# Splitting the experts' weights on GpSimd, with a new order of the early steps

**Profiler page.** One profiled execution on the slowest core, in us unless ns is written; L12 is line 12 of the kernel. 1 busy time (PEld: TensorE's weight loads), 2 busy tenths in 40 slices (PEclk: granted clock), 3 DMA queues, 4 the chain that ended last, 5 costly groups with the idle time before them and its releaser, 6 DMA issues.

```text
span 1121.7 us, 20999 instructions
## 1 busy us (share of the span) xinstructions
PE 959.5 (86%) x6008; PEld 856.3 (76%) x6008; DVE 799.8 (71%) x2461; ACT 643.4 (57%) x1219; POOL 545.2 (49%) x552
## 2 busy tenths in 40 slices
PE   2756579989999899999999999999998988799940
PEld 1546468989998777877878787878878888799940
DVE  5887888665578677798887878786667765455853
ACT  4222146546776678576767676867455555477720
POOL 1177655540277437760505050505052677777772
PEclk9877799999999999999999999999899999899985
DMA  9311233234455211110101010101212333433765
GB/s 373 123 47 53 88 89 105 93 118 135 125 166 147 74 43 45 50 38 3 38 3 37 1 39 1 39 1 39 58 44 58 84 92 87 126 111 109 235 200 188
DMA packets 65150, 98.24 MB, mean 88 GB/s; under 512 B 14000, under 2 KB 48432, under 8 KB 64368
## 3 DMA queue, kind: packets, MB, share of 16 engines
q1 hardware_dynamic: 47760, 61.34, 17.7%
q0 software_dynamic: 17280, 35.56, 10.1%
HBM read 51.36 MB, written 49.48 MB: 90 GB/s over the span
## 4 chain that ended last, share of the span: by engine, by line
PE 64%; DVE 17%; issue 7%; ACT 5%; POOL 3%; DMA 2%; SPq 2%; POOLq 0%; DVEq 0%; ACTq 0%
PE accs L509 4%; PE rp L509 4%; PE rp L623 4%; PE accs L511 4%; PE accs L510 4%; PE rp L510 4%; PE rp L511 4%; PE rp L625 4%; PE rp L624 4%; PE m L515 3%; PE rp L567 3%; PE rp L568 3%; PE rp L613 3%; POOL ys L1388 3%; PE accs L641 3%
## 5 line engine op out<-in xcount | busy, mean ns | idle before, releaser
L1364 POOL DMA_INDIRECT xs<-xn,idx x256 | 259.2, 1013 | 378.8 <-DVE idx L1111 278.0
L1409 POOL DMA_INDIRECT yg<-ys,row x128 | 131.7, 1029 | 113.2 <-DMA ys<-yo 66.9
L1388 POOL DMA_INDIRECT ys<-v_lf,ids x156 | 150.9, 967 | 65.1 <-issue 43.6
L1215 DVE TENSOR_TENSOR es_l<-rp,es_h 128x256 fp32r<-128x256 f32 x156 | 65.9, 422 | 119.3 <-ACT u L817 118.9
L898 ACT ACTIVATE ua<-rp 128x1024 f32<-128x1024 f32 x64 | 65.5, 1024 | 119.6 <-PE rp L511 118.6
L623 PE MATMUL rp<-wb,es_h 128*128 x312 | 115.3, 369 | 9.4 <-issue 7.7
L808 ACT ACTIVATE es_h<-rp 128x256 fp32r<-128x256 f32 x156 | 59.6, 383 | 107.5 <-PE rp L625 101.8
L509 PE MATMUL accs<-a_h,v_h 128*128 128x512 f32 x256 | 105.6, 413 | 6.4 <-DVE gate L1324 4.5
L511 PE MATMUL accs<-a_l,v_h 128*128 128x512 f32 x256 | 102.7, 401 | 0.0
L510 PE MATMUL accs<-a_h,v_l 128*128 128x512 f32 x256 | 102.4, 400 | 0.0
L625 PE MATMUL rp<-wb,es_h 128*128 x312 | 101.9, 327 | 0.0
(11 more groups left out here) (211 smaller groups left out, 2848.5 us busy)
## 6 DMA issues: line engine op xcount, KB each, us to landing
xld<-xs SPq DMA_DIRECT2D x78, 130.0 KB
xld<-xs SPq DMA_DIRECT2D x78, 128.0 KB
ys<-yo SPq DMA_DIRECT2D x78, 128.0 KB, 2.1
yz<-ys SPq DMA_DIRECT2D x32, 256.0 KB, 4.3
X<-x SPq DMA_DIRECT2D x8, 512.0 KB, 16.6
xs<-xn,idx POOLq DMA_INDIRECT x256
out<-X SPq DMA_DIRECT2D x16, 256.0 KB, 3.1
ys<-v_lf,ids POOLq DMA_INDIRECT x156, 2.5
```

The lines of the kernel that those rows point to most:

```text
L1364: gp.indirect_dma_start(out=xs[g.k], out_offset=at, in_=xn_tile(i, t, g.width), in_offset=None)\
L1388: gp.indirect_dma_start(out=ys[TILES[f][m][0].k], out_offset=at, in_=tile(leaving(m), k), in_offset=None)\
L1409: gp.indirect_dma_start(out=yg[:, at % 4, q, j, :], out_offset=None, in_=ys[g.k], in_offset=place)\
```

**Old kernel.**

- median of three runs: 1124.31 us (1121.58 to 1124.97)
- profiled execution: 1123.53 us
- its span: 1121.7 us
- PE busy: 959.5 us (86%)
- DVE busy: 799.8 us (71%)
- ACT busy: 643.4 us (57%)
- POOL busy: 545.2 us (49%)
- mean granted PE clock: 0.948 of full speed

**Computes.**

```python
def ffn(x):                        # x: layernormed, T x 128
    scores = softmax(x @ gate_w.T)             # 8 experts
    idx = top_k(scores + gate_b, 2)
    rw = scores where chosen, else 0
    h = silu((x @ w1[e] + b1[e]) * (x @ w3[e] + b3[e]))     # 176 wide
    y = sum_e rw[:, e] * (h @ w2[e] + b2[e])
    return y + shared_expert(x)

x = x + 0.5 * ffn(layernorm(x))
x = x + attention(layernorm(x))    # squared-relu scores, gate, W_out
x = x + 0.5 * ffn(layernorm(x))
```

**Patch.** The subtraction that folds the biases into the experts' up weights (`last_e`) and the one that leaves their low part (`low_e`) go from VectorE to GpSimd; ScalarE waits on a semaphore of its own for the first (`moved_e`). In the slot table, `high_e` goes from 8 to 10, `high_down` from 10 to 14, and attention's five weight steps from 15..22 to 20..27. In the preparation of the first mixture, `prefix` stands in front of `down` in slot 17, and `place` in front of `residual` in slot 18.

```diff
--- before.py
+++ after.py
@@ -90,7 +90,7 @@
 PREP = [
     dict(stats0=0, stats1=1, rstd=2, root=3, norm0=6, norm1=7, turn0=7, split0=8, turn1=8, split1=9, logits=10, third_a=10,
          third=11, shift=11, first_a=11, silu=12, times_a=12, rest=12, third_b=13, act_a=13, softmax=13, times_b=13,
-         act_b=14, order=14, rank=15, select=16, down=17, prefix=17, residual=18, place=18,
+         act_b=14, order=14, rank=15, select=16, prefix=17, down=17, place=18, residual=18,
          weights=19),
     dict(stats0=0, stats1=2, rstd=4, root=5, norm0=7, turn0=8, norm1=8, split0=9, turn1=10, split1=11, logits=12, shift=13,
          silu=14, third_a=15, softmax=15, order=16, third=16, first_a=16, rank=16, times_a=17, rest=18, select=18, prefix=18,
@@ -108,7 +108,7 @@
 
 PARTS_QK = (1, 0, 3), (0, 0, 5), (0, 1, 7), (1, 1, 7)
 EXP_START = 50
-WEIGHTS = dict(last_a=0, high_a=1, low_a=3, last_e=6, high_e=8, high_down=10, low_e=12, norm_s=15, fold_s=16, bias_s=17, high_s=18, low_s=22)
+WEIGHTS = dict(last_a=0, high_a=1, low_a=3, last_e=6, high_e=10, low_e=12, high_down=14, norm_s=20, fold_s=21, bias_s=22, high_s=23, low_s=27)
 
 
 def group_of(i):
@@ -408,7 +408,7 @@
         collected = [sem(f"collected{k}") for k in range(SUM_RING)]
         info_done, second_done, sum_done = sem("info_done"), sem("second_done"), sem("sum_done")
         out_stored = sem("out_stored")
-        init_done, cast_done, moved, w_hi = sem("init_done"), sem("cast_done"), sem("moved"), sem("w_hi")
+        init_done, cast_done, moved, moved_e, w_hi = (sem(k) for k in ("init_done", "cast_done", "moved", "moved_e", "w_hi"))
         wa_ready, we_ready, w2_ready, ws_ready, lnf_done = (
             sem(k) for k in ("wa_ready", "we_ready", "w2_ready", "ws_ready", "lnf_done"))
         norm, route, xsum, tabs = Tick(sem("norm")), Tick(sem("route")), Tick(sem("xsum")), Tick(sem("tabs"))
@@ -735,7 +735,7 @@
                     act_fn(gw[:, 0:E], ra[:, A_GATE:A_GATE + E], ACT.Copy)
                     act_fn(sbw_h[:], ra[:, A_REST:A_REST + P], ACT.Copy).then_inc(w_hi, 1)
                 elif name == "high_e":
-                    act.wait_ge(moved, 2)
+                    act.wait_ge(moved_e, 1)
                     act_fn(columns(0, UP), re[:].rearrange("p (e w) -> p e w", w=UP), ACT.Copy).then_inc(w_hi, 1)
                 elif name == "high_down":
                     act.wait_ge(w2_loaded, 16)
@@ -976,12 +976,6 @@
                     low(gw[:, E:], ra[:, A_GATE:A_GATE + E], gw[:, 0:E])
                     low(wb[:, SHARED + W_UL:SHARED + W_UL + UP], ra[:, 0:UP], wb[:, SHARED:SHARED + UP])
                     low(sbw_l[:], ra[:, A_REST:A_REST + P], sbw_h[:]).then_inc(wa_ready, 1)
-                elif name == "last_e":
-                    dve.wait_ge(we_loaded, 32)
-                    v.tensor_tensor(re[:], re[:], le[:], ALU.subtract).then_inc(moved, 1)
-                elif name == "low_e":
-                    dve.wait_ge(w_hi, 2)
-                    low(columns(W_UL, UP), re[:].rearrange("p (e w) -> p e w", w=UP), columns(0, UP)).then_inc(we_ready, 1)
                 elif name == "norm_s":
 
                     v.tensor_scalar(lnf[:, 0:P - 1], first[:, K_FOLD:K_FOLD + P - 1], c(C_LNS), None, ALU.mult)
@@ -1354,7 +1348,13 @@
             last.then_inc(init_done, 1)
 
             def weights(name):
-                pass
+                if name == "last_e":
+                    pool.wait_ge(we_loaded, 32)
+                    gp.tensor_tensor(re[:], re[:], le[:], ALU.subtract).then_inc(moved_e, 1)
+                elif name == "low_e":
+                    pool.wait_ge(w_hi, 2)
+                    gp.tensor_tensor(columns(W_UL, UP), re[:].rearrange("p (e w) -> p e w", w=UP), columns(0, UP).bitcast(F32),
+                                     ALU.subtract).then_inc(we_ready, 1)
 
             def scatter(i, j):
```

**Estimate beforehand.** The end was taken to follow the first places, set by VectorE's order of work: 11 us leave that path, 2 us come back, shorter GpSimd waits save 1 us, so minus 10 us: 1114 us, 8 times in 10 between 1109.5 and 1118.5.

**Effect.** Run time stayed within half a per cent, down by 0.28%.

The kernel after the change took 1120.87 us in the median of 20 runs, beside 1123.44 us of the kernel before in the same series. One of the 20 took 1276.35 us at a mean granted clock of 0.737, where the others had 0.944 to 0.954, and is left out of the ratio. The ratio is 0.9972, with a 95% interval of 0.9960 to 0.9984: faster, but by 2.6 us and not by 10. The profiled execution took 1121.4 us, with a span of 1119.6 us.

A forecast was written before the change was run, and what follows sets the result against it.

The forecast's parts named there:

- the end follows the time of the first places: Before the first scatter: GpSimd idles until the first places, then scatters back to back until 135.5 us, when experts can start.
- Letting the places overtake the residual: First mixture's preparation: places no longer stand behind the residual, which waited 1.27 us and ran 1.23 us; about 2.4 us.
- GpSimd's shorter waits: GpSimd's row scatters: earlier places also shrink its later waits, 1 us in all.
- moving attention's weight steps: VectorE before the places: attention's bias step moves behind them, an estimated 0.7 us, with smaller pieces near 1 us.
- Taking 1.58 us of waiting and two passes of 3.09 and 3.08 us from VectorE: VectorE before the first places: the transfer wait, the subtraction and the second weight pass all leave the path.
- GpSimd's passes were put at 6 us each: The two moved weight passes: estimated at twice VectorE's 3.08 us, ending near 31 us, well before the first places.
- 4.6 forecast: First normalization on VectorE: without the wait and subtraction it begins about 4.6 us earlier than near 18.6 us.
- ScalarE's later down-weight copies: ScalarE before the first down product's silu and next batch's splits: some 5 passes of 1.04 us, charged 2 us.

**Why the prediction was wrong.**

It forecast 1114 us, 10 us of gain; the measured gain is 2.6 us (1120.87 beside 1123.44 us, ratio 0.9972). The direction was right, the size was not. The main cause: a second path, TensorE's preparation in front of the first expert tile, ended at the same time as the scatters and moved by only 3.5 us, where the scatters moved by 8; and part of what it should have gained was lost because GpSimd's long passes hold VectorE up.

- **The step that failed first: "the end follows the time of the first places".** It took GpSimd's row scatters, issued back to back until 135.5 us, for the one thing that lets the experts start. In the old kernel two paths ended there together: the first tile's rows had landed at 139.99 us, and TensorE, which works through the fifth batch's down product and two small products before the tile, came to it at 140.04 with no idle time. The change shortened the two by different amounts. The places came 8.2 us earlier (42.88 instead of 51.06 us; 9 were forecast), the last scatter of the group 7.9 us earlier, and the tile landed at 134.46 us; but TensorE's preparation, which follows VectorE's chain from batch to batch, was only 3.5 us earlier and took the tile at 136.51 us. With the new order put alone into the old kernel, the places came 1.9 us earlier and the tile landed 1.3 us earlier, but TensorE took it at 140.63 us, and the kernel took 1123.15 us, ratio 1.0008 (0.9992 to 1.0024). When GpSimd was made to wait for the residual of each batch, so that the first scatter came at 51.75 us as in the old kernel, the kernel took 1118.91 us, ratio 0.9966 (0.9945 to 0.9986): the median shows no loss. In the trace of that run, however, the tile was waited for until 139.82 us, and 3.2 us of its lead came near 790 us, where the granted clock stayed at 1.00 instead of 0.83, so it proves little by itself.

- **So terms of the sum bought nothing by themselves.** Letting the places overtake the residual (2.4 us) and GpSimd's shorter waits (1 us) shorten the way to the places and not TensorE's chain; the new order alone shows it. What moving attention's weight steps (1 us) is worth was not tried by itself.

- **The step that was missing, and the main cause of what was lost on the chain: VectorE stands still while GpSimd runs its passes.** Taking 1.58 us of waiting and two passes of 3.09 and 3.08 us from VectorE should move the first residual by 7 us or so; it moved by 4.0 in the profiled execution, and by 6.2 with GpSimd's passes left out. During the passes two 128x8 steps of VectorE took 2.54 and 6.21 us instead of 0.17 and ended with the passes. With the same passes cut into 16 pieces each, the kernel took 1116.04 us, ratio 0.9939 (0.9921 to 0.9958). With no passes at all (bias fold left out, low part zero) it took 1116.08 us, ratio 0.9937 (0.9914 to 0.9961). So by the medians the long passes cost about 4 us of the 7 that could be had, and pieces give nearly all of it back, although the pieces take longer in sum. In the traces it is less clear: near 780 us, at the same product, the kernel with pieces led the change's by 2.4 us, and the one without passes, in which ScalarE's wait for them is gone too, by 3.8. A further 3.2 us of the pieces' lead came from a granted clock of 1.00 instead of 0.83 between 780 and 800 us. The Trainium skill, "SBUF — State Buffer", section "Who interferes with whom", describes a port pair shared by the two engines that is locked for a whole instruction by whichever of them issues first. The trace agrees: the 6.21 us step began 0.02 us behind GpSimd's pass and ended with it.

- **The hold is also a matter of luck.** GpSimd's first pass starts when the weights' transfer lands, between 15.4 and 16.0 us in these traces, and VectorE normalizes until about 16.05. In the change's profiled execution the pass began at 15.96 us and the eight normalization steps took 2.13 us. In both other traces with the long passes and this early code (scatters held back, order undone) it began at 15.57 and 15.61, the steps took 8.04 and 8.06, and the first residual came at 49.60 and 49.17 us, as late as in the old kernel. How often each case occurs is not known.

- **What was right.** GpSimd's passes were put at 6 us each, ending near 31 us; they took 6.13 and 6.20 and ended at 30.95. The Trainium skill, "GPSIMD Engine Reference", section "3.1 Elementwise — side-by-side cycle accounting", measured an f32 tensor_tensor add with N = 2048 at 1.96 times VectorE's time on GpSimd; here it is 6.13 / 3.09 = 1.98. The normalization started 4.7 us earlier, 4.6 forecast. The 2 us charged for ScalarE's later down-weight copies were not seen on VectorE in the change's profiled execution: the next batch's split at 40.28 us had no wait in front of it. In the two executions with the longer hold it waited 0.64 and 0.54 us for ScalarE.

- **What stays open** is the worth of the new order beside the moved passes. Alone it gives nothing; with the passes in pieces, taking it back raises the ratio from 0.9939 to 0.9986, and part of that came with the granted clock near 790 us. Down products that ran longer at the low clock make 1.6 us of the 3.5 us by which the fifth batch's residual came later; what made them run low was not found.

**What to carry to other kernels.**

When a buffer-filling engine looks busy to the end of a stage, look at the first instruction of the next stage, at the one before it on the same engine, and at the time when the data landed. No idle time means that this engine's own chain is at least as long as the filler's; if the data landed only just before, both paths decide, and shortening one gives no more than the other gives too. Work that is moved to GpSimd is not free for VectorE even where no semaphore joins them; give it in short instructions (or, which was not tried here, at a time when VectorE works from PSUM), and look for tiny VectorE steps with long durations. A start that hangs on a transfer's landing can fall on either side of another engine's step, so one trace shows one of two cases. And before a whole time is put down to an early step, compare the same instruction in both traces along the way: here 3 us came and went with the granted clock near 790 us.

**What the runs showed of the hardware that was not expected.**

- Not every VectorE step is held. Under GpSimd's first pass the statistics (0.87 us for four), the aggregation (0.63) and the split out of PSUM (0.69) took what they take elsewhere; held were 128x8 steps between SBUF tiles and the normalization, a tensor_scalar of 127 columns with its mean and inverse deviation read from SBUF.
- Short pieces bound the hold but don't remove it: steps of 0.17 us took 0.48, and four normalization steps 2.12 us instead of 1.11, in a stretch in which GpSimd ran pieces of 176 columns.
- Cutting the passes cost GpSimd 8.27 and 9.89 us in place of 6.13 and 6.20.
- Behind a wait of TensorE for VectorE between 779 and 788 us, 1.65 to 1.68 us long in every trace, the granted clock over 780 to 800 us was 0.83 in five of the eight traces, 0.91 in one and 1.00 in two. The full clock was worth 3.2 us; what decides was not found.
